# A graph layer with a mixture of experts: adding stores for the second share, earlier list ends, and front rounds with two buffers

### Which function is being tuned?

```python
xn = layernorm(x)                                  # 6250 x 256
w = sigmoid(relu(xn[src] @ W1 + b1) @ W2 + b2)     # 200000 edges, sorted by dst
gnn = segment_sum(xn[src] * w, dst) / segment_sum(w, dst)    # 0 where a node has no edge
d = xn per head - its mean; s = d / (std + eps)    # 8 heads of 32
k, v = kw * s + kb, vw * s + vb
mix = xn @ (k.T @ v / 6250) + xn                   # within each head
x = x + gnn + mix
f = layernorm(x)
top2, share = softmax of the two highest of softmax(relu(f @ R1 + r1) @ R2 + r2)
out = x + sum over the two of share * (relu(relu(f @ A + a) @ B + b) @ C + c)   # 6 experts
```

### Which lines change?

The first choices' tiles now store their result (row plus share) into the output itself; the second choices' tiles hold only their share and store it with an add, so the table of first results and the fetches from it are gone. The empty row that ends the lists has a place of its own and is made before the last blocks; the rows past the lists are written during the dense rounds, and the six ends of the first lists are issued half by the SyncE queue and half by ScalarE. The last block has a third token row, so it doesn't share one with the block two before it. In the front, the transposed rows go from PSUM straight to their place, the deviations, the scaled rows and two small tiles have two buffers each, the products of a round are summed two rounds later, and all rounds are written out without loops. The last two mixing batches are done at the last turn of the sort. The diff is cut to its core; parameters that go with removed arguments are left out.

```diff
 GATED_AT = {(16, 6): (0, 6), (17, 16): (6, 18), (17, 6): (18, 26), (18, 17): (26, 43), (18, 6): (43, BLOCKS)}
-MIX_AT = {(16, 6): (0, 1), (17, 16): (1, 4), (17, 6): (4, 6), (18, 17): (6, 10), (18, 6): (10, 11)}
 MIX_LAG = 5
-MIX_AFTER = {1: 11, 7: 12}
 MIX_BATCHES = -(-BLOCKS // MIX_TILES)
+MIX_AT = {(16, 6): (0, 1), (17, 16): (1, 4), (17, 6): (4, 6), (18, 17): (6, 10), (18, 6): (10, MIX_BATCHES)}
...
-        xs, dev = (slots(early(2 * DIM)) for _ in range(2))
-        zed = early(2 * HALVES * (P + 1)).rearrange("p (k n) -> p k n", n=P + 1)
-        xsT, sqT = (early(2 * DIM).rearrange("p (h n) -> p h n", h=HALVES) for _ in range(2))
+        xs, *dev = (slots(early(2 * DIM)) for _ in range(3))
+        zed = [early(2 * HALVES * (P + 1)).rearrange("p (k n) -> p k n", n=P + 1) for _ in range(2)]
+        sqT = early(2 * DIM).rearrange("p (h n) -> p h n", h=HALVES)
         hid = early(2 * P)
-        std, std_eps, over_std = (early(2 * HEADS) for _ in range(3))
+        std = early(2 * HEADS)
+        std_eps, over_std = ([early(2 * HEADS) for _ in range(2)] for _ in range(2))
...
-        no_token = gath_mem[:, COLS:COLS + TOKEN]
+        no_token = late_mem[:, 2 * DIM + TOKEN:2 * DIM + 2 * TOKEN]
...
         ordered_chunks = ordered.rearrange("p (t q) -> p t q", q=P)
+        def end_lists(engine, regs, first):
+            engine.load(regs[0:EXPERTS // 2], tails[0:1, first:first + EXPERTS // 2].bitcast(I32))
+            for e in range(EXPERTS // 2):
+                at = engine.snap(regs[e], min_val=0, max_val=TOP * SEGMENTS * SEGMENT - P)
+                engine.dma_start(token_lists[bass.ds(at, P), 0:ENDS], no_token[:, 0:ENDS]).then_inc(tails_listed[0], 16)
...
             load_mixed(FULL - 2, FULL, 0, FULL)
+            sp.wait_ge(S["no_token_ready"], 3)
+            for k in range(TOP):
+                at = (k * SEGMENTS + EXPERTS) * SEGMENT
+                sp.dma_start(token_lists[at:at + P, :], no_token).then_inc(S["none_listed"], 16)
...
             def load_tiles(i, reused, cols):
-                sp.load(tile_regs, tile_row[:, bass.ds(FFN_SLOTS * i, FFN_SLOTS)])
+                if reused:
+                    sp.load(tile_regs, tile_row[:, bass.ds(FFN_SLOTS * i, FFN_SLOTS)])
                 for s in range(FFN_SLOTS):
+                    if not reused and s % FIRST_LOADS == 0:
+                        sp.load(tile_regs[s:s + FIRST_LOADS], tile_row[:, s:s + FIRST_LOADS])
+                    if not reused and s == 0:
+                        sp.wait_ge(S["none_listed"], 16 * TOP)
+                        sp.wait_ge(S["row_listed"], 32 * BLOCKS)
+                        sp.wait_ge(tails_listed[0], 16 * EXPERTS)
-            sp.wait_ge(S["no_token_ready"], 2)
-            for k in range(TOP):
-                at = (k * SEGMENTS + EXPERTS) * SEGMENT
-                sp.dma_start(token_lists[at:at + P, :], no_token).then_inc(S["none_listed"], 16)
             sp.wait_ge(S["tails_ready"], 1)
-            sp.load(tile_regs[0:EXPERTS], tails[0:1, 0:EXPERTS].bitcast(I32))
-            for e in range(EXPERTS):
-                at = sp.snap(tile_regs[e], min_val=0, max_val=TOP * SEGMENTS * SEGMENT - P)
-                sp.dma_start(token_lists[bass.ds(at, P), :], no_token).then_inc(tails_listed[0], 16)
-            sp.wait_ge(S["none_listed"], 16 * TOP)
-            sp.wait_ge(S["row_listed"], 32 * BLOCKS)
+            end_lists(sp, tile_regs, 0)
             sp.wait_ge(S["tiles_ready"], 1)
-            sp.wait_ge(tails_listed[0], 16 * EXPERTS)
...
                 of, to = (v.rearrange("p k (h c) -> p k h c", c=HEAD_DIM)
-                          for v in (dev[:, 0:tiles, :].rearrange("p s (h n) -> p (s h) n", n=P), zed[:, 0:halves, 0:P]))
+                          for v in (dev[u % 2][:, 0:tiles, :].rearrange("p s (h n) -> p (s h) n", n=P), zed[u % 2][:, 0:halves, 0:P]))
                 pool.wait_ge(S["var_ready"], 2 * u + 2)
-                nc.gpsimd.tensor_tensor(over_std[:, 0:heads], std_eps[:, 0:heads], minus_one[:, 0:heads], ALU.pow).then_inc(S["pool_step"], 1)
+                nc.gpsimd.tensor_tensor(over_std[u % 2][:, 0:heads], std_eps[u % 2][:, 0:heads], minus_one[:, 0:heads], ALU.pow).then_inc(S["pool_step"], 1)
-                pool.wait_ge(S["z_summed"], u + 1)
+                pool.wait_ge(S["z_summed"], max(u, 1))
-            with nc.gpsimd.Fori(0, PAIRS) as u:
+            for u in range(PAIRS):
...
                 list_tokens(2 * q - 1, 2 * q - 1, 1)
+            pool.wait_ge(S["mixed_stored"], 16 * MIX_BATCHES)
+            nc.gpsimd.memset(no_token, 0.0).then_inc(S["no_token_ready"], 1)
+            nc.gpsimd.memset(token_row[LAST_ROW][:, SHARE_AT + TOP:X2_AT], 0.0).then_inc(S["no_token_ready"], 1)
+            pool.wait_ge(S["no_token_ready"], 2)
+            nc.gpsimd.iota(no_token[:, ID_AT:ID_AT + 1].bitcast(I32), pattern=[[0, 1]], base=NO_TOKEN,
+                           channel_multiplier=1).then_inc(S["no_token_ready"], 1)
             list_tokens(FULL - 1, FULL - 1, 1)
-            list_tokens(FULL, FULL, 0)
+            list_tokens(FULL, FULL, LAST_ROW)
...
-            pool.wait_ge(S["chosen_final"], 1)
-            nc.gpsimd.memset(no_token, 0.0).then_inc(S["no_token_ready"], 1)
-            pool.wait_ge(S["no_token_ready"], 1)
-            nc.gpsimd.iota(no_token[:, ID_AT:ID_AT + 1].bitcast(I32), pattern=[[0, 1]], base=NO_TOKEN,
-                           channel_multiplier=1).then_inc(S["no_token_ready"], 1)
             pool.wait_ge(S["tails_ready"], 1)
-            pool.wait_ge(S["no_token_ready"], 2)
+            pool.wait_ge(S["no_token_ready"], 3)
             pool.wait_ge(S["row_listed"], 32 * BLOCKS)
+            pool.wait_ge(tok_loaded[FFN_SLOTS - 1], 16)
...
-            def store_share(m, s, to, last_row):
+            def store_share(m, s, adding):
                 pool.nop().then_inc(S["slot_free"], 1)
-                nc.gpsimd.indirect_dma_start(out=to, out_offset=id_of(s), in_=tok[:, s, X2_AT:X2_AT + DIM], in_offset=None,
-                                             bounds_check=last_row, oob_is_err=False).then_inc(tok_stored[s], 16)
-            def fetch_share(i, s):
-                row = s % FFN_SLOTS
-                pool.wait_ge(tok_loaded[row], 16 * (FFN_UNROLL // FFN_SLOTS * i + s // FFN_SLOTS) + 16)
-                pool.nop().then_inc(S["slot_free"], 1)
-                nc.gpsimd.indirect_dma_start(out=tok[:, row, X2_AT:X2_AT + DIM], out_offset=None, in_=first_shares, in_offset=id_of(row),
-                                             bounds_check=BLOCKS * P - 1, oob_is_err=False).then_inc(first_in[s % PACK_SLOTS], 16)
+                nc.gpsimd.indirect_dma_start(out=out, out_offset=id_of(s), in_=tok[:, s, X2_AT:X2_AT + DIM], in_offset=None,
+                                             bounds_check=NODES - 1, oob_is_err=False,
+                                             compute_op=ALU.add if adding else ALU.bypass).then_inc(tok_stored[s], 16)
                 for s in range(FFN_UNROLL):
-                    store_share(FFN_UNROLL * i + s, s % FFN_SLOTS, first_shares, BLOCKS * P - 1)
+                    store_share(FFN_UNROLL * i + s, s % FFN_SLOTS, False)
-            for s in range(AHEAD):
-                fetch_share(firsts, s)
-            with nc.gpsimd.Fori(firsts, 2 * firsts - 1) as i:
+            with nc.gpsimd.Fori(firsts, 2 * firsts) as i:
                 for s in range(FFN_UNROLL):
-                    fetch_share(i, s + AHEAD)
-                    store_share(FFN_UNROLL * i + s, s % FFN_SLOTS, out, NODES - 1)
-            for s in range(FFN_UNROLL):
-                if s + AHEAD < FFN_UNROLL:
-                    fetch_share(2 * firsts - 1, s + AHEAD)
-                store_share(FFN_UNROLL * (2 * firsts - 1) + s, s % FFN_SLOTS, out, NODES - 1)
+                    store_share(FFN_UNROLL * i + s, s % FFN_SLOTS, True)
...
                 act.wait_ge(S["xT_ps"], u + 1)
-                act.wait_ge(S["dev_ps"], u)
-                act.wait_ge(S["xT_filed"], u)
-                nc.scalar.activation(xsT[:, :, 0:tiles * P], ps_xT[:, :, 0:tiles * P], ACT.Copy).then_inc(S["xT_ready"], 1)
-            def file_turned(u, tiles):
-                act.wait_ge(S["xT_ready"], u + 1)
                 act.wait_ge(S["x_norm"], 1)
-                nc.scalar.activation(xnT[:, :, bass.ds(2 * P * u, tiles * P)], xsT[:, :, 0:tiles * P], ACT.Copy).then_inc(S["xT_filed"], 1)
+                nc.scalar.activation(xnT[:, :, 2 * P * u:(2 * u + tiles) * P], ps_xT[:, :, 0:tiles * P], ACT.Copy).then_inc(S["xT_ready"], 1)
...
                 act.wait_ge(S["dev_ps"], u + 1)
-                act.wait_ge(S["zed_ready"], u + 1)
-                nc.scalar.activation(dev[:, 0:tiles, :], ps_dev[:, 0:tiles, :], ACT.Copy).then_inc(S["dev_ready"], 1)
+                act.wait_ge(S["zed_ready"], max(u, 1))
+                nc.scalar.activation(dev[u % 2][:, 0:tiles, :], ps_dev[:, 0:tiles, :], ACT.Copy).then_inc(S["dev_ready"], 1)
```

(88 more changed lines are left out.)

### What does the profiler show before the change?

How to read it: one execution, slowest core, us unless ns; L and a number is a source line. 1 busy time by engine, 2 the same in 40 slices (tenths; PEclk the granted TensorE clock), 3 DMA queues, 4 the chain that set the end, 5 groups by cost and what they waited for, 6 DMA issues and landing times.

```text
span 1726.7 us, 40180 instructions
## 1 busy us (share of the span) xinstructions
PE 1428.3 (83%) x12059; PEld 1329.7 (77%) x12059; DVE 1354.0 (78%) x3945; ACT 811.1 (47%) x1983; POOL 665.5 (39%) x669
## 2 busy tenths in 40 slices
PE   0147878646559999999999999999999399999896
PEld 0136777535559999999999999999999399998786
DVE  8998879889958788878888888888887556666565
ACT  1114556336625455555555555555555155555453
POOL 1563565664411222222222222222222323338777
PEclk9767889767779999999999999999999699999998
DMA  7000000003334111111011101110111344433442
GB/s 187 11 1 1 1 1 1 1 18 122 119 105 122 45 41 39 43 41 44 34 49 37 49 34 49 37 48 34 46 40 46 129 135 144 130 102 108 123 129 73
DMA packets 68547, 108.68 MB, mean 63 GB/s; under 512 B 14306, under 2 KB 47849, under 8 KB 68231
## 3 DMA queue, kind: packets, MB, share of 16 engines
q1 hardware_dynamic: 50726, 57.78, 11.9%
q0 software_dynamic: 17760, 50.16, 8.3%
HBM read 52.41 MB, written 57.47 MB: 64 GB/s over the span
## 4 chain that ended last, share of the span: by engine, by line
PE 60%; issue 15%; DVE 11%; POOL 7%; DMA 3%; ACT 1%; SPq 1%; DVEq 1%; another core or an unknown queue 0%; POOLq 0%; ACTq 0%
PE turned L1400 17%; PE front L1400 17%; PE turned L1382 9%; DVE sort_mem L1704 7%; POOL acc_mem L781 6%; PE turned L1541 4%; PE front L1541 4%; PE front L1561 3%; PE front L1429 1%; PE front L1422 1%; PE turned L1534 1%; DMA gath_mem<-in_dst 1%; DVE sort_mem L1801 1%; DVE sort_mem L1712 1%; ACT a_ring L1138 1%
## 5 line engine op out<-in xcount | busy, mean ns | idle before, releaser
L1801 DVE TENSOR_TENSOR sort_mem<-lane_bf,sort_mem 128x512 bf16<-128x512 bf16 x1372 | 519.0, 420 | 145.6 <-PE turned L1382 131.6
L1138 ACT ACTIVATE a_ring<-turned 128x384 fp32r<-128x384 f32 (+1 forms) x686 | 373.4, 544 | 408.9 <-PE turned L1382 405.3
L1400 PE MATMUL turned<-y_all,a_ring 128*128 128x258 f32 x2450 | 387.1, 296 | 8.8 <-ACT a_ring L1138 8.8
L1400 PE MATMUL front<-y_all,a_ring 128*128 128x258 f32 x2352 | 377.4, 297 | 1.1 <-ACT a_ring L1138 1.1
L1704 DVE TENSOR_TENSOR sort_mem<-sort_mem 128x320 f32<-128x320 f32 (+2 forms) x568 | 325.6, 634 | 3.0
L1400 PEld LDWEIGHTS turned<-y_all,a_ring 128*128 128x128 f32 x2450 | 317.5, 190 | 12.9 <-issue 11.2
L1400 PEld LDWEIGHTS front<-y_all,a_ring 128*128 128x128 f32 x2352 | 306.1, 190 | 4.7 <-ACT a_ring L1138 1.4
L1382 PE MATMUL turned<-sort_mem 128*128 128x128 bf16 (+1 forms) x2695 | 259.6, 217 | 3.8 <-DVE sort_mem L1801 2.0
L1382 PEld LDWEIGHTS turned<-sort_mem 128*128 128x128 bf16 x2695 | 139.6, 98 | 40.3 <-DVE sort_mem L1801 9.2
L1339 PE MATMUL turned<-ident,sort_mem 128*128 128x128 f32 x286 | 57.8, 368 | 105.9 <-DVE sort_mem L1704 105.2
L855 POOL TENSOR_TENSOR feat_mem<-feat_mem,ln_eps 128x1 f32<-128x1 f32 x49 | 13.2, 270 | 337.7 <-DVE feat_mem L1865 337.7
(11 more groups left out here) (250 smaller groups left out, 2120.5 us busy)
## 6 DMA issues: line engine op xcount, KB each, us to landing
base<-token_lists SPq DMA_DIRECT2D x54, 258.0 KB
base<-token_lists SPq DMA_DIRECT2D x54, 130.0 KB
gated_rows<-tab_mem SPq DMA_DIRECT2D x49, 128.5 KB, 3.1
late_mem<-mixed_rows SPq DMA_DIRECT2D x49, 128.0 KB
mixed_rows<-base SPq DMA_DIRECT2D x12, 512.0 KB
feat_mem<-in_L_ffn_expert_w SPq DMA_DIRECT2D x18, 256.0 KB, 5.6
base<-in_x SPq DMA_DIRECT2D x1, 3136.0 KB
base<-in_x SPq DMA_DIRECT2D x1, 2352.0 KB
```

The lines of the kernel that those rows point to most:

```text
L1138: nc.scalar.activation(a_ring[:, k % 2, :, :].rearrange("p s n -> p (s n)")[:, 0:width], ps_a[k % 2][:, 0:width], ACT.Copy).then_inc(S["a_ ...
L1400: last = nc.tensor.matmul(ps_agg[odd], a_ring[:, k % 2, n, :], y_part(t, part), start=(t == 0 and part == 0), stop=(t == BLOCKS - 1 and pa ...
L1801: nc.vector.tensor_tensor(hot[:, k % 2, 0:pairs, :, :], lane_bf[:, :, :].unsqueeze(1).broadcast_to([P, pairs, P, 2]), edges.unsqueeze(2).b ...
```

### How fast was the old version?

| what | value |
|---|---|
| time, median of 3 (lowest, highest) | 1731.37 us (1729.70, 1732.82) |
| the profiled execution: time, span | 1728.47 us, 1726.7 us |
| TensorE busy | 1428.3 us, 83% |
| VectorE busy | 1354.0 us, 78% |
| ScalarE busy | 811.1 us, 47% |
| GpSimd busy | 665.5 us, 39% |
| moved by DMA | 108.68 MB, mean 63 GB/s |

### What was expected?

Each of four touched stages had its own bound: VectorE in the sort, except when idle for late turned halves, TensorE in the first dense round. The gains, 12 + 4 + 8 + 16 = 40 us off 1731.4, gave 1691 us, range 1668 to 1712.

### What happened to the run time?

The edit saved 2.8% of the run time.

The changed kernel takes 1684.38 us (median of 4, 1680.79 to 1689.71) against 1732.09 us (median of 4, 1729.70 to 1737.94): 47.7 us less, ratio 0.9722 with a 95% interval from 0.9686 to 0.9758. The profiled execution has a span of 1683.5 us against 1726.7, 43.2 us less.

| stretch | before, us | after, us | difference |
|---|---|---|---|
| start to the sort's last exchange | 480.7 | 455.7 | -25.0 |
| from there to the first dense matmul | 15.2 | 16.2 | +1.0 |
| first dense round | 22.1 | 17.5 | -4.6 |
| the other dense rounds, to the last matmul | 832.8 | 840.8 | +8.0 |
| from there to the first turned tile of the experts | 30.7 | 26.1 | -4.6 |

The account below looks back on a forecast made before the run.

Parts of the forecast that it names:

- the sum of 40 us: Whole kernel: 12 (sort) + 4 (mixing batches) + 8 (list ends, third row) + 16 (experts' second half) off 1731.4 us.
- The sort: Sort: VectorE's idle time for turned halves, delivered late behind front rounds, partly goes; about a third of 37.6 us, 12 us.
- Shorter rounds: Front rounds: one copy less on ScalarE, TensorE two rounds without GpSimd's power and product; part of VectorE's idle time goes.
- The end of the front: End of the front, the sums over the nodes: stays a chain; no separate size given.
- The experts' second half: Experts' second half: without GpSimd's fetch per tile, the 23 missing third-layer matmuls, nearly 6 tiles of 2.86 us, return: 16 us.
- The way to slower: Experts' adding stores: draining at 4 us each, not under 2.86, 54 add 62 us: about 1769 us; slower 0.06.
- The list ends and the third row: Between dense rounds and experts: own buffer, earlier empty row, two issuing queues take about 8 us off; the landing stays.
- The mixing batches: First dense round: batches eleven and twelve move to the sort's last turn, where TensorE is idle; about 4 us.

### Why was the prediction right?

The main cause of the 47.7 us is twofold. In the sort, TensorE no longer stands still for the product behind GpSimd's power before it turns VectorE's keys: it waited 20.9 us for that product before and not at all after, and the sort's last exchange starts 25.0 us earlier. With one buffer and the earlier sums put back into the changed kernel the wait is 19.3 us, and the last exchange starts at 479.5 us again (455.7 changed, 480.7 before). In the second half of the experts, GpSimd issues one transfer per tile instead of two: with the fetch put back, the changed kernel takes 328.3 us from first to last third-layer matmul instead of 308.4, and 1704.83 us in all instead of 1684.38; with the adding stores alone the kernel before takes 1717.18 us instead of the 1739.38 measured beside it. The forecast was 1691 us with a range of 1668 to 1712, and 1684.38 us was measured. The direction, the place of each gain and the range held; the sort was sized at half and the list ends too high. That the sum of 40 us came near the 47.7 is partly luck: in the traces the sort gave 13 us more than was said, and 8 us went the other way in the dense rounds.

- **The sort, said to give a third of 37.6 us of idle time, or 12 us.** The mechanism held: front rounds stood ahead of the turns, and a lag of two rounds took the wait away. The size failed. 29.6 of the 37.6 us went, and the trace of the kernel before showed why a third was too little: six times, 20.9 us in all, TensorE stood still for a product. In the turn that was read closely this took 4.34 us, behind a power of 8.74 us that ran under VectorE's own exchanges. A lag doesn't shorten such a wait, it removes it. Shorter rounds, the reason that was given, did little: with only the buffers and the lag undone, 23.8 of the 25.0 us came back. The end of the front (the sums over the nodes) was said to stay a chain and so to keep its share of the idle time. It is still a chain, in which TensorE waits 5.9 us for GpSimd, but VectorE's wait of 4.13 us behind it is gone from the trace of the changed kernel; with one buffer (4.13 us) and with the front's edits alone (4.14 us) it is there. The gain is not the same in every setting: with the front's edits alone in the kernel before the last exchange starts at 463.1 us, 17.6 us earlier.
- **The experts' second half, said to give 16 us.** The mechanism held, and the size within what the traces can tell. From first to last third-layer matmul the time fell by 14.3 us, 322.7 to 308.4. The stretches without the change of halves are back at 56 matmuls in 40 us; the one with it still has 52, so four of the 23 matmuls that were counted as missing didn't come back, and the 19 others are worth 13.6 us. With the fetch GpSimd needs 3.25 us for a tile, and TensorE 2.86: over 54 tiles that is 21 us, an estimate. Two more traces with the fetch took 328.3 us (put back into the changed kernel) and 329.4 us (only the front changed), and all four with adding stores 306.8 to 308.4 us, so the gain lies between 14 and 23 us.
- **The way to slower, adding stores that drain too slowly.** It didn't come about. Where they run, the DMA share is 0.55 to 0.58 instead of 0.32 to 0.42, so they do cost more; TensorE waits 1.0 us in all in the second half.
- **The list ends and the third row, said to give 8 us.** About 5 us were measured: from the last dense matmul to the first turned tile 30.7, 31.1 and 31.1 us in three traces without this part, 25.1 to 26.2 in four with it. The term was sized too high: 8 us is nearly both waits that were named, 2.90 and 5.30 us, though the landing was said to stay. The wait of 2.90 us for a list store lay mostly beside the last dense matmuls and the steps behind them: the step after it followed the last matmul's start by 1.9 us before and 1.5 us after. More came from the earlier empty row and from issuing: the first list end followed the issue of the last list store by 0.7 us instead of 3.3, and issuing took at most 2.68 us for three on each of two queues instead of 3.69 us for six on one. The landing of the ends stayed as forecast, 4.99 us instead of 5.30, with two queues issuing. The Trainium skill's page "Trainium Kernel Development and Optimization", section "Key Constraints", says that transfers from several queues run on the same 16 engines, so that issuing from more of them saves only issue time; the two landings agree.
- **The mixing batches, said to give 4 us.** The first dense round went from 22.1 to 17.5 us, and to 21.2 with the batches put back. In the whole time this can't be told from nothing: 1686.26 us, ratio 0.971, with the batches put back, 0.9722 without.
- **What the sum left out.** The other dense rounds take 8.0 us more in the trace after. That is not shown to be a cost of the change. The even rounds took 815.5 us in the one profiled execution of the kernel before, and 820.3 us in a kernel that differs from it only behind them, with the adding stores alone; the five others show 821.5 to 823.5. Most of the extra time is TensorE's waiting for ScalarE's copies of the turned one-hot matrices: 9.9 us ahead of the dense matmuls in the kernel before, 17.0 in the changed one. That execution took 1728.47 us, and every other one of the kernel before that was timed took 1728.95 to 1750.76. Why ScalarE's copies come later in one execution than in another stays open.

The parts add up as far as the runs can tell: the front alone gave 18.4 us and the adding stores alone 22.2 us by their medians (14 to 32 and 15 to 31 us by their intervals); with the 5 us of the list ends and the 4 us of the mixing that is about 50 us, against 47.7 measured.

### What carries over to other kernels?

Where an engine waits for a copy that stands behind unrelated work in another engine's queue, look for the longest operation that the unrelated work itself waits for, and let the queue go past it by one more buffer; here shortening the work was not needed. A helper's operation can take three times as long in one round as in the next, beside the very engine that will later wait for it, so read its duration round by round beside that engine's runs, not as a mean. Where an engine does nothing but issue transfers, compare its issue time per tile with the pace of the bottleneck: one transfer less per tile is worth the difference, even if the one that is left takes longer.

### What did the runs show of the hardware?

GpSimd's power on 128x16 numbers took between 2.90 and 10.34 us in the kernel before (spans on GpSimd are rough). In the three timelines that were read, of the kernel before, of the changed kernel and of the changed kernel with one buffer, it was 8.74, 8.11 and 8.15 us where it lay under a run of 20 exchanges of VectorE with both inputs in SBUF, and it ended 0.9 us after the run's end. But most powers under such runs were quick. In the kernel before, of the powers that were GpSimd's first instruction beside a run, the seven that began 0.41 to 1.27 us after the run's start took 3.03 to 3.31 us, and the five that began 1.98 to 3.60 us after it lasted until 0.9 us past the run's end. A run of 20 that a power went through took 10.7 to 10.9 us, and one that held a power off 9.97 us. The Trainium skill's page "SBUF — State Buffer", section "SBUF: two separate sides", describes the port pair that VectorE and GpSimd share as an exclusive lock, held for a whole instruction, which a VectorE operation with two SBUF inputs takes against a GpSimd operation that reads SBUF. The quick powers agree with this; the slow ones waited for the end of a run of 12 to 24 instructions, not of one. No run took the exchanges away from beside the power, so this cause is read from the timelines, and not isolated.

An adding store of 128 rows took GpSimd 1653 ns to issue on the mean. In the changed kernel from 1560 to 1660 us the software queue took 38.6% of the 16 engines' time for 4.36 MB of them; the kernel before, from 1440 to 1530 us, needed 12.1% for 3.97 MB of plain stores in 90 us. That is 8.9 us of the 16 engines for a megabyte with the add, and 2.7 us without.
